# Second attention of a fused block: query and key projections at four steps instead of one, and the end of the merge split over two steps

## The diff under test

In tiles 1 to 5 of the second attention the four groups of query and key matmuls (six matmuls each) and the copies out of their banks go from step 1 to steps 1, 10, 18 and 25, their float16 parts from steps 5 to 8 to steps 4, 13, 21 and 28. GpSimd's order is rewritten to suit. The merge is cut after the reciprocal: in the second attention shuffle and multiply come one step later, behind the next step's clip, except at step 31 and for the last group. Two weight transposes a tile for the second feed-forward layer (tiles 3 to 6) go from steps 18 and 24 to 20 and 29. The first attention keeps its order.

```diff
                 v.wait_ge(s["nd"], 4 * i + n + 1)
                 v.reciprocal(rden[:, c, :], nd[:, c, 1, :]).then_inc(s["rd"], 1)
+
+            def divide(self, v, i, n):
+                s = self.s
+                bb, c = n // 2, n % 2
                 v.wait_ge(s["rd"], 4 * i + n + 1)
                 v.stream_shuffle(rown[:, c, :], rden[:, c, :], [(x + DH) % 32 for x in range(32)]).then_inc(s["rown"], 1)
...
-                    return dict(QK=0, HIGH=23, VAL=7)
-                return dict(QK=1, HIGH=5, VAL=6) if i else dict(QK=20, HIGH=24, VAL=26)
+                    return dict(QK=(0, 0, 0, 0), HIGH=(23, 24, 25, 26), VAL=7)
+                if i == 0:
+                    return dict(QK=(20, 20, 20, 20), HIGH=(24, 25, 26, 27), VAL=26)
+                return dict(QK=(1, 10, 18, 25), HIGH=(4, 13, 21, 28), VAL=6)
...
-                if has_a and g == w["QK"]:
-                    for k in range(4):
+                for k in range(4):
+                    if has_a and g == w["QK"][k]:
                         self.qk(pe, a, k)
...
-                if has_a and g == w["QK"]:
-                    for k in range(4):
+                for k in range(4):
+                    if has_a and g == w["QK"][k]:
                         self.copy_qk(act, a, k)
...
-                if has_a and g - w["HIGH"] in range(4):
-                    self.high_qk(act, a, g - w["HIGH"])
+                if has_a and g in w["HIGH"]:
+                    self.high_qk(act, a, w["HIGH"].index(g))
...
                 if i and g == 4 + self.LAG:
                     self.normalise(v, l, 3)
+                    if self.first:
+                        self.divide(v, l, 3)
+                if i and not self.first and g == 5 + self.LAG:
+                    self.divide(v, l, 3)
...
                     self.normalise(v, i, (g - 12 - self.LAG) // 8)
+                    if self.first or g == 31:
+                        self.divide(v, i, (g - 12 - self.LAG) // 8)
+                if not self.first and g in (13 + self.LAG, 21 + self.LAG):
+                    self.divide(v, i, (g - 13 - self.LAG) // 8)
...
+            def pool_tile2(self, p, i):
+                a, l = i + 2, i - 1
+                has_a = a < NT
+                if has_a:
+                    self.low_qk(p, a, range(0, 1))
+                self.low_out(p, l, 3)
+                if i >= 2:
+                    self.ln.pool_lo(p, i - 2)
+                if has_a:
+                    self.low_qk(p, a, range(1, 2))
+                self.low_out(p, i, 0)
+                if has_a:
+                    self.low_qk(p, a, range(2, 3))
+                self.low_out(p, i, 1)
+                if has_a:
+                    self.low_qk(p, a, range(3, 4))
+                self.ln.steps(p, l)
+                self.low_out(p, i, 2)
...
-                        if 3 <= i <= 6 and g in (18, 24):
-                            ffn1.pe_turn(pe, 2 * (i - 3) + g // 24)
+                        if 3 <= i <= 6 and g in (20, 29):
+                            ffn1.pe_turn(pe, 2 * (i - 3) + g // 29)
```

More of the change, by code:

```diff
@@ L1272, in pool_tile @@
                 has_a = a < NT
-                if self.first and has_a:
+                if not self.first:
+                    self.pool_tile2(p, i)
+                    return
+                if has_a:
                     for k in range(4):
                         self.squares(p, a, k)
-                if not self.first and has_a:
-                    self.low_qk(p, a)
                 if i:
                     self.low_out(p, l, 3)
-                if self.first and has_a:
+                if has_a:
                     self.q_root(p, a)
@@ L1872, in _ @@
                             ffn1.act_sign(act, 4 * (i - 2) + (9, 17, 21, 29).index(g))
-                        if 3 <= i <= 6 and g in (19, 25):
-                            ffn1.act_turn(act, 2 * (i - 3) + g // 25)
+                        if 3 <= i <= 6 and g in (21, 30):
+                            ffn1.act_turn(act, 2 * (i - 3) + g // 30)
                 for i in range(NT):
@@ L1924, in _ @@
                             att0.normalise(v, LAST, 3)
+                            att0.divide(v, LAST, 3)
                             att0.ln.dve_scale(v, LAST - 1)
@@ L1979, in _ @@
                             att1.normalise(v, LAST, 3)
+                            att1.divide(v, LAST, 3)
                             att1.ln.dve_scale(v, LAST - 1)
```

## The program it belongs to

```python
xn = _layernorm(x, ln_gamma, ln_beta)
Q = (xn @ Wq.T).reshape(B, M, H, Hd).transpose(0, 2, 1, 3)
K = (xn @ Wk.T).reshape(B, M, H, Hd).transpose(0, 2, 1, 3)
V = (xn @ Wv.T).reshape(B, M, H, Hd).transpose(0, 2, 1, 3)
scores = jnp.clip(jnp.einsum('bhqd,bhkd->bhqk', Q, K) * scale, -10.0, 10.0)
attn = jax.nn.softmax(scores, axis=-1)
out = jnp.einsum('bhqk,bhkd->bhqd', attn, V)
return x + 0.1 * (out.transpose(0, 2, 1, 3).reshape(B, M, D) @ Wo.T + bo)
```

## The kernel as it stood

| | before |
|---|---|
| time, median of 3 | 949.93 us |
| profiled execution: its time; its span | 953.06 us; 951.0 us |
| TensorE matmul busy | 766.0 us (81%) |
| TensorE weight load busy (overlaps) | 474.3 us (50%) |
| VectorE busy | 654.6 us (69%) |
| ScalarE busy | 516.3 us (54%) |
| GpSimd busy | 379.9 us (40%) |
| second attention's clips, first to last start | 572.3 to 841.5 us |
| mean granted TensorE clock | 0.886 of full |

### Its profile

The page is one execution under the profiler, slowest core; times in us unless marked ns, Lnnn a source line. Parts: engine busy times, 40 slices in busy tenths (PEclk is TensorE's granted clock), DMA queues, the critical chain, the costliest instruction groups (busy, mean ns, idle before and its releaser), DMA issues.

```text
span 951.0 us, 19020 instructions
## 1 busy us (share of the span) xinstructions
PE 766.0 (81%) x6872; PEld 474.3 (50%) x6872; DVE 654.6 (69%) x1568; ACT 516.3 (54%) x1091; POOL 379.9 (40%) x622
## 2 busy tenths in 40 slices
PE   1856786888878888777988996878889888978996
PEld 1634454555545455433655763444455545435664
DVE  8975675748586675744576678678877888876443
ACT  2346455455565656454344654556676666554554
POOL 7214223254645533214363563213324331344654
PEclk9978789998999998867998998887797987679998
DMA  8003306050321404000000057054234413000111
GB/s 252 2 1 72 68 6 172 1 117 9 66 51 23 73 3 72 2 2 1 1 2 1 15 94 153 19 96 72 44 58 87 58 45 42 1 1 15 30 29 43
DMA packets 64862, 45.18 MB, mean 48 GB/s; under 512 B 9601, under 2 KB 63457, under 8 KB 64769
## 3 DMA queue, kind: packets, MB, share of 16 engines
q1 hardware_dynamic: 64768, 43.97, 23.9%
HBM read 30.34 MB, written 13.43 MB: 46 GB/s over the span
## 4 chain that ended last, share of the span: by engine, by line
PE 41%; DVE 26%; issue 11%; ACT 8%; POOL 5%; DMA 2%; SPq 1%; POOLq 0%; DVEq 0%; ACTq 0%
DVE rden L1088 6%; PE bank L897 6%; PE bank L881 5%; PE bank L806 5%; DVE pr L1077 4%; POOL r L1667 4%; PE bank L1365 4%; PE bank L840 3%; PE bank L860 3%; PE bank L918 3%; DVE nd L1085 3%; DVE rown L1090 2%; PE bank L246 2%; PE bank L1380 2%; PE bank L825 2%
## 5 line engine op out<-in xcount | busy, mean ns | idle before, releaser
L881 PE MATMUL bank<-qs,ks 114*128 114x164 f16 (+1 forms) x1024 | 160.3, 261 | 29.6 <-ACT pr L973 17.0
L1051 DVE TENSOR_REDUCE mx<-bank 82x3 f32<-82x492 f32 (+1 forms) x192 | 113.2, 606 | 59.3 <-PE bank L840 57.9
L897 PE MATMUL bank<-pr,vp 82*32 82x164 f32 x2048 | 143.0, 357 | 12.7 <-ACT pr L976 12.6
L973 ACT ACTIVATE pr<-bank 82x328 f32<-82x328 f32 x256 | 105.7, 435 | 59.5 <-PE bank L881 57.3
L881 PEld LDWEIGHTS bank<-qs,ks 114*128 114x128 f16 (+1 forms) x1024 | 85.5, 106 | 104.3 <-issue 31.4
L1077 DVE TENSOR_SCALAR pr<-bank 82x328 f32<-82x328 f32 x256 | 112.8, 487 | 34.1 <-PE bank L881 34.0
L1128 POOL TENSOR_TENSOR ol<-on,oh 128x164 f16<-128x164 f32 x64 | 31.7, 496 | 208.0 <-ACT oh L1010 208.0
L976 ACT ACTIVATE pr<-pr 82x1312 f32<-82x1312 f32 x64 | 82.9, 1295 | 40.3 <-DVE pr L1077 39.8
L840 PE MATMUL bank<-ks,qs 112*128 112x164 f16 x512 | 73.2, 251 | 23.9 <-DVE mx L1051 17.0
L1122 POOL TENSOR_TENSOR qkl<-qc,qkh 128x328 f16<-128x328 f32 x64 | 51.6, 807 | 63.8 <-ACT qkh L964 62.8
L1088 DVE RECIPROCAL rden<-nd 128x164 f32<-128x164 f32 x64 | 75.4, 1178 | 2.2
(11 more groups left out here) (231 smaller groups left out, 1633.3 us busy)
## 6 DMA issues: line engine op xcount, KB each, us to landing
qs<-bounce SPq DMA_DIRECT2D x112, 82.0 KB, 3.3
ks<-bounce SPq DMA_DIRECT2D x112, 82.0 KB, 4.3
bounce<-qkh SPq DMA_DIRECT2D x32, 164.0 KB, 2.4
bounce<-qkl SPq DMA_DIRECT2D x32, 164.0 KB, 3.1
out<-r SPq DMA_DIRECT2D x8, 320.0 KB
r<-in_txt SPq DMA_DIRECT2D x4, 512.0 KB, 10.1
r<-in_L_ffn_w SPq DMA_DIRECT2D x2, 1024.0 KB, 8.0
xs<-in_x SPq DMA_DIRECT2D x3, 576.0 KB, 7.0
```

Source lines behind the costliest of these rows:

```text
L881: m = pe.matmul(self.expb[g % self.ER][:, kt * S:(kt + 1) * S], ks_flat[par][0:self.KX, k0:k0 + P], qs[par][hh][0:self.KX, c * JJ + jj, bb ...
L897: m = pe.matmul(self.avb[c][32 * jj:32 * jj + 32, hh * S:(hh + 1) * S], vp[par][:, bb, kt, c * JJ + jj, hh, :], pr[:, t % PR, jj, kt * S:( ...
L973: act.activation(pr[:, t % PR, jj, :], self.expb[g % self.ER][0:SH, 0:T], ACT.Exp, scale=DH ** -0.5).then_inc(s["ex"], 1)
L1051: v.tensor_reduce(mx[:, bb, qt, 8 * hh + p0:8 * hh + p0 + n], self.maxb[u % 2][0:SH, 0:n * S].rearrange("p (h k) -> p h k", h=n), AX.X, AL ...
```

## A guess before measuring

In tiles 1 to 5 VectorE's clip waits for scores behind four groups at step 1. Spreading gains about 11 us, gives 5 back, the merge cut adds 1: 949.9 - 6 - 1, about 943 us, range 935 to 949.

## Measured

Run time went down by 0.97%.

The changed kernel takes 942.08 us, median of eight runs (939.16 to 946.40), against 950.32 us for the kernel before, also of eight (946.08 to 953.91). The ratio is 0.9903 with a 95% interval of 0.9879 to 0.9928: 8 to 9 us faster, under 1% of the time. The profiled execution took 943.50 us with a span of 941.5 us.

A forecast was written before the change was run, and what follows sets the result against it.

The forecast's parts named there:

- the cut of the merge: Second attention: one clip passing ahead of shuffle and multiply frees a bank sooner, VectorE's busy time stays; 1 us gained.
- the main mechanism: Tiles 1 to 5: four groups at step 1 stand before the next scores, so VectorE's clip waits; spreading nets 6 us.
- The block's cost: Step 1, tiles 1 to 5: four groups cost at least 1.55 us, taken as 2.2, about 11 us over five tiles.
- The raise from 1.55 to 2.2 us: Block at step 1: 2.2 us taken because the clip's longest wait, 5.1 us, is far over tile 5's 1.97 us.
- The matmuls of a single group at step 1: Tiles 1 to 5: the group left at step 1 should be hidden by the banks already filled.
- The groups at steps 18 and 25: Tiles 1 to 5: they stand where VectorE is the slower engine and cost perhaps 0.2 us together.
- The group at step 10: Tiles 1 to 5, between values and projection, TensorE already late: charged nearly in full, 0.8 us.
- the prediction gave back 5 us: Groups at steps 10, 18 and 25 give back about 1.0 us per tile, 5 us in all.
- Moving the two weight transposes: Transposes of weights, two moved: claimed neutral, no time gained or lost.
- The slower outcome: Tiles 1 to 5: four scattered groups each delay scores 0.83 us, 3.3 against 1.55; near 958 us, slower chance 0.10.

## Afterwards

### Why the prediction was right, and where one step missed

**The main cause.** Before the change, four groups of query and key matmuls stood in front of the scores of step 2, and VectorE drained the filled score banks and waited. Spreading the groups over steps 1, 10, 18 and 25 is what made the kernel faster. Alone, with the merge left whole, it gave a ratio of 0.9927 (0.9894 to 0.9960); the cut of the merge alone gave 0.9984 (0.9956 to 1.0011). In the trace the stretch from the reciprocal of step 31 to that of step 7, which holds step 1, fell from 48.95 to 36.21 us over the five tiles that have groups, as three of its four groups had left it. The other stretches of these tiles gave 3.6 us of this back.

**The time.** Forecast were 943 us, 7 us under the time before, in a range of 935 to 949 us. Measured were 942.08 us against 950.32 us. The direction and the main mechanism were right; that the total came so close is in part luck, since three terms of the sum were off and offset each other.

**The block's cost was read too small.** The prediction compared tile 5, which has the block (8.56 us), with tile 6, which has none (7.01 us), found 1.55 us at least, and took 2.2 us a tile, 11 us in all. Measured: 12.7 us, 2.5 us a tile. The two tiles did not have the same clock. Here is the stretch of tile 6 before the change, and the same tile in the kernel with spread groups and the whole merge, whose program is the same there (stretch, us, busy time by engine, granted clock, share and rate of DMA):

```profile
782.54:789.55 7.01, 5.41 (x44) 2.90 (x45) 5.83 (x13) 3.50 (x6) 3.50 (x9) 0.64 1.09 141
777.52:783.58 6.06, 4.03 (x58) 2.18 (x54) 5.95 (x15) 3.20 (x5) 5.12 (x14) 1.00 0.89 156
```

At the full clock, which tile 5 had, the tile without a block takes 6.06 us, and 8.56 - 6.06 = 2.5 us. The raise from 1.55 to 2.2 us went the right way for a wrong reason: the longest wait of 5.1 us, on which it rests, is not one of these five blocks. It is that of tile 0's block at step 20, which the change leaves where it is:

```profile
608.17 0.50 DVE L1077 TENSOR_SCALAR pr<-bank 82x328 f32<-82x328 f32 x1 [5.07 <-PE bank L881]
```

The waits behind the five blocks that were spread were 1.97 to 3.35 us, 13.0 us together.

**The matmuls of a single group at step 1 are hidden, as forecast.** The stretch took 6.54, 6.44 and 6.46 us in tiles 3 to 5 of the changed kernel, although the granted clock was 0.67, 0.75 and 1.00 there. A length that hardly moves with the clock is not set by TensorE alone. VectorE is busy for 5.7 to 5.8 us of it. Quite free the group is not: at the full clock, in tile 5, VectorE waits for ScalarE's L995, which makes an input of the merge and runs just behind the float16 part of the group (L964, step 4):

```profile
748.81 0.46 ACT L964 ACTIVATE qkh<-qc 128x328 f16<-128x328 f32 x1
749.18 0.66 ACT L995 ACTIVATE far<-bank,half_hi 128x164 f32<-128x164 f32 x2
749.88 0.56 DVE L1085 SCALAR_TENSOR_TENSOR nd<-bank,half_lo,far 128x328 f32<-128x328 f32 x1 [0.68 <-ACT far L995]
```

The tile without a group and without this wait took 6.06 us at that clock, so a group at step 1 may cost some 0.4 us by way of ScalarE, an estimate from these two tiles that no run tests.

**The step that missed: "The groups at steps 18 and 25 stand where VectorE is the slower engine, and cost perhaps 0.2 us together."** They cost about 1.1 us a tile: the stretch from step 15 to 23 grew by 4.34 us over five tiles, that from 23 to 31 by 1.01 us. The reasoning went by which engine is busier and overlooked a bank. At step 15 TensorE writes the mean of the layer norm into bank 0, and VectorE centres from it at step 16, behind a merge. The third group wants bank 0 at step 18, and TensorE, which runs ahead of VectorE, stood for 1.55 us in tile 4 and 8.1 us over the five tiles. With that group in bank 1 the wait was gone and the stretch fell by 2.6 us, of which about 2.1 us are left when stretches with a like clock are compared. That wait is thus about half of the 4.34 us; the cause of the other half, and of the 1.01 us at step 25, stays open. In the time of the kernel the difference (0.9865 against 0.9884) was too small for these runs.

The Trainium skill, page "PSUM — Partial Sum Buffer", section "Summary: rules for kernel authors", says of reading PSUM while a matmul runs: "Target a **different bank** (or at least a different quadrant); sem-guard by bank". Here the kernel's own guard of the bank is what TensorE stood at: the same matmuls at the same step waited 1.55 us in the bank that VectorE had still to read, and not at all in the other. What happens without a guard no run here shows.

**The group at step 10 was charged too much.** Forecast were 0.8 us a tile. Over tiles 2 to 5 the stretch from step 7 to 15 grew by 0.76 us, 0.19 us a tile; in tile 1 it shrank by 2.55 us, while its granted clock rose from 0.68 to 1.00. Too small a cost at step 18 and too large a one at step 10 offset each other: the prediction gave back 5 us, and the three later stretches gave back 3.6 us.

**The cut of the merge** was put at 1 us. Alone it was not told from nothing (0.9984, 0.9956 to 1.0011). Tiles 6 and 7, which have no groups, became 1.05 us shorter together, but this is no measure of the cut: with the groups spread and the merge whole they were 2.16 us shorter than before. Whether it helps more beside the spread groups stays open: with it 0.9884 (0.9852 to 0.9917) and without it 0.9927 overlap. Moving the two weight transposes was put at nothing; it was not tried by itself.

**The clock.** The prediction has no term for it. The stage's granted clock rose from 0.82 to 0.88 between the two traces, which could pass for the cause. It is not what shortened the stretch around step 1: in tiles 3 and 4 this had a lower clock after the change (0.67 and 0.75) than before (0.83 and 0.77) and was still 2.68 and 3.43 us shorter. Nor does it account for the stage: the spread groups with the merge whole took 222.35 us at 0.84, and the block of four with the merge cut 230.33 us at 0.83. But a part of the kernel's gain goes with it. Over the whole kernel the clock was 0.877 to 0.892 in 19 runs of the kernel before and 0.894 to 0.907 in six of the changed one, and within each kernel a higher clock goes with a shorter time. Where the two come nearest, the kernel before took 949.62 us at 0.892 and the changed one 944.30 and 944.55 us at 0.894, some 5 us less. Why the clock rose is not shown.

**The slower outcome** that was named, four groups each delaying the scores in full for 958 us, did not come: the matmuls at step 1 did not hold back the scores, and those at steps 10 and 25 cost about 0.2 us each a tile instead of 0.83. The one at step 18 did cost 0.87 us a tile.

### What to carry to other kernels

When one in-order engine feeds another through a few banks, count how much foreign work in one piece the filled banks can cover: here the matmuls of one group (0.83 us) were hidden in tiles 3 to 5 whatever the clock, a second cost 0.4 to 1.4 us there, and four cost 2.5 us a tile more than one. Before moving such a piece, look up not only which engine is busy at the new place but who still has to read the bank it claims. When a cost is read as the difference of two stretches, look up the granted clock of both and take several pairs: here one stretch at 1.00 less one at 0.64 gave 1.55 us, and like against like gave 2.5 us.

### What the runs showed of the hardware

The price of a TensorE block hangs on the clock in the few microseconds in which it falls. In the trace before the change a group of six matmuls of 328 columns took 690.90 - 690.07 = 0.83 us in tile 3 (the rows ahead of the prediction name it tile 4), at a granted clock of 1.00 (2.4 GHz), and 720.64 - 719.02 = 1.62 us in tile 4, at 0.50 (1.2 GHz). That is 0.138 and 0.27 us for each matmul. The Trainium skill, page "TensorE: Matmul & The Clock Gate", section "Wait — 56ns, not 53.3ns?", gives the distance of matmuls in a row as columns over 2.4 GHz plus about 2.5 ns when warm, and over 1.2 GHz when cold; an estimate from that page is 0.139 and 0.273 us for 328 columns, and the traces agree.

Busy time of TensorE is no measure of its work: with the same 1889 matmul records in the stage its busy time was 192.03 us before and 181.43 us after, at a granted clock of 0.82 and 0.88, while VectorE's stayed at 188.66 and 188.46 us.
